# Batch 1's self attention moved among batch 0's head groups, and the split of weights re-dealt between GpSimd and VectorE

## The edit

The events of batch 1's self attention no longer come after those of batch 0 but among them. The self attention's value projection of batch 0 moves into cross group 7. Each of the 8 cross groups has three low halves of probabilities; VectorE makes three of the 24 (the last one of groups 1, 3 and 7) instead of six (of groups 0 to 5). Twelve weight pieces instead of nine are split in the attention stage: low halves of 6 on GpSimd, 6 on VectorE. The 12 of the mixture stage are all made by VectorE, two before each update; GpSimd has nothing left to do there.

```diff
-M_PIECES = {"at": range(0, 3 * 3), "ex1": range(3 * 3, 3 * E1)}
+M_PIECES = {"at": range(0, 3 * 4), "ex1": range(3 * 4, 3 * E1)}
+M_LOW_BY = ["pool" if j < 6 else "dve" for j in range(3 * E1)]
...
         if e >= M_STAGED:
-            sp.wait_ge(core.m_low, 3 * (e - M_STAGED + 1))
+            wait_low(core, sp, 3 * (e - M_STAGED + 1))
...
+def wait_low(core, eng, n):
+
+    for by in ("pool", "dve"):
+        after(eng, core.m_low[by], M_LOW_BY[:n].count(by))
...
-            (6, 1): [("sxr", 0, 0)], (6, 3): [("sx", 0, 0), ("cnorm", 1, 0)], (7, 1): [("sqk", 0, 0)],
-            (7, 3): [("sturn", 0, 0), ("chT", 1, 0)],
-            (8, 2): [("shalf", 0, 0)],
-            (8, 3): [("sq1T", 0, 0), ("skT", 0, 0), ("cnorm", 1, 1), ("smax", 0, 0), ("skT", 0, 1), ("sq1T", 0, 1),
-                     ("chT", 1, 1), ("cwo", 1, 0), ("cwo", 1, 1), ("sln", 1, 0), ("smax", 0, 1), ("sv", 0, 0), ("sq2T", 0, 0),
-                     ("sq1T", 0, 2)]}
+            (6, 1): [("sxr", 0, 0)], (6, 3): [("sx", 0, 0), ("cnorm", 1, 0)], (7, 1): [("sqk", 0, 0), ("sv", 0, 0)],
+            (7, 3): [("sturn", 0, 0), ("chT", 1, 0)], (8, 2): [("shalf", 0, 0)],
+            (8, 3): [("sq1T", 0, 0), ("skT", 0, 0), ("cnorm", 1, 1), ("chT", 1, 1), ("cwo", 1, 0), ("cwo", 1, 1)]}
...
-    fill = {0: [("sxr", 1, 0)], 1: [("sx", 1, 0)], 2: [("sqk", 1, 0)]}
-    for c in range(H1 // HG):
-        order += first(c, "sst") + first(c + 2, "smax") + first(c + 1, "sq2T") + first(c - 1, "spv") + first(c + 3, "sq1T")
-        order += fill.get(c, [])
-    order += [("sturn", 1, 0), ("spv", 0, 3), ("shalf", 1, 0), ("sout", 0, 0), ("sq1T", 1, 0), ("skT", 1, 0), ("shT", 0, 0),
-              ("smax", 1, 0), ("skT", 1, 1), ("sq1T", 1, 1), ("sv", 1, 0), ("smax", 1, 1), ("sq2T", 1, 0), ("sq1T", 1, 2)]
...
-    for c in range(H1 // HG + 1):
-        order += second(c, "sst") + second(c + 2, "smax") + second(c + 1, "sq2T") + second(c - 1, "spv") + second(c + 3, "sq1T")
-        order += fill.get(c, [])
+    order += [("sln", 1, 0), ("smax", 0, 0), ("sq1T", 0, 1), ("sxr", 1, 0), ("skT", 0, 1), ("sx", 1, 0), ("smax", 0, 1),
+              ("sq2T", 0, 0), ("sq1T", 0, 2), ("sqk", 1, 0), ("sst", 0, 0), ("smax", 0, 2), ("sq2T", 0, 1), ("sv", 1, 0),
+              ("sturn", 1, 0), ("sst", 0, 1), ("sq2T", 0, 2), ("shalf", 1, 0), ("sq1T", 0, 3), ("smax", 0, 3), ("spv", 0, 0),
+              ("sq1T", 1, 0), ("skT", 1, 0), ("sst", 0, 2), ("sq2T", 0, 3), ("smax", 1, 0), ("skT", 1, 1), ("spv", 0, 1),
+              ("sq2T", 1, 0), ("sq1T", 1, 1), ("sst", 0, 3), ("smax", 1, 1), ("spv", 0, 2), ("sst", 1, 0), ("sq2T", 1, 1),
...
+              ("sst", 1, 3), ("spv", 1, 1), ("shn", 0, 0), ("spv", 1, 2), ("srouter", 0, 0), ("spv", 1, 3), ("sout", 1, 0),
+              ("shT", 1, 0), ("swo", 1, 0), ("swo", 1, 1), ("shn", 1, 0), ("srouter", 1, 0)]
...
-M_HIGHS_AFTER = {("cx", 1, 0): 5, ("chigh", 0, 5): 1, ("chigh", 0, 11): 1, ("sq2T", 0, 1): 1, ("sq2T", 0, 2): 1}
-M_LOWS_AFTER = {("cq1T", 0, 0): 4, ("clow", 0, 4): 1, ("clow", 0, 10): 1, ("sxr", 1, 0): 1, ("sturn", 1, 0): 2}
-CLOW_BY = {(g, t): "dve" if t == CT - 1 and g < 6 else "pool" for g in range(B * H1 // HG) for t in range(CT)}
+M_HIGHS_AFTER = {("cx", 1, 0): 5, ("chigh", 0, 5): 1, ("chigh", 0, 11): 1, ("sq2T", 0, 1): 1, ("sq2T", 0, 3): 1,
+                 ("sq2T", 1, 0): 1, ("sq2T", 1, 2): 1, ("sst", 1, 3): 1}
+M_LOWS_AFTER = {"pool": {("cq1T", 0, 0): 4, ("clow", 0, 4): 1, ("clow", 0, 10): 1},
+                "dve": {("sq1T", 0, 3): 2, ("smax", 1, 3): 2, ("sout", 1, 0): 2}}
+CLOW_BY = {(g, t): "dve" if t == CT - 1 and g in (1, 3, 7) else "pool" for g in range(B * H1 // HG) for t in range(CT)}
...
-            @block.gpsimd
-            def _(pool):
-                pool.wait_ge(dve_step, CHOICE_STEPS)
-                for j in M_PIECES["ex1"]:
-                    mixture_low(core, pool, j)
-
...
                     if e >= 1:
+                        for j in M_PIECES["ex1"][2 * (e - 1):2 * e]:
+                            mixture_low(core, dve, j)
                         update(e - 1)
...
-                    pe.wait_ge(core.m_low, 3 * e + 2)
+                    wait_low(core, pe, 3 * e + 2)
```

More of the change, by code:

```diff
@@ L1100, in _ @@
                 pe.transpose(placeb[0:S, BE:2 * BE], taken[:], idr).then_inc(place_written, 1)
-CHOICE_STEPS = 21
 ARRAYS_AFTER = [13, 17, 21, 25]
@@ L1366, in mixture_low @@
     eng.tensor_tensor(core.m_split[e][:, 1, n, :], core.m_staged[:, e % M_STAGED, n, :], core.m_split[e][:, 0, n, :],
-                      ALU.subtract).then_inc(core.m_low, 1)
+                      ALU.subtract).then_inc(core.m_low[M_LOW_BY[j]], 1)
 def attention_order():
@@ L1397, in attention_order @@
         order += of(g + 3, "cq1T") + of(g - 1, "cpv", HG, 3) + fill.get((g, 3), [])
[L1399 to L1403, removed]
-    fill = {0: [("sxr", 1, 0)], 1: [("sx", 1, 0)], 2: [("sqk", 1, 0)]}
-    for c in range(H1 // HG):
-        order += first(c, "sst") + first(c + 2, "smax") + first(c + 1, "sq2T") + first(c - 1, "spv") + first(c + 3, "sq1T")
-        order += fill.get(c, [])
-    order += [("sturn", 1, 0), ("spv", 0, 3), ("shalf", 1, 0), ("sout", 0, 0), ("sq1T", 1, 0), ("skT", 1, 0), ("shT", 0, 0),
-              ("smax", 1, 0), ("skT", 1, 1), ("sq1T", 1, 1), ("sv", 1, 0), ("smax", 1, 1), ("sq2T", 1, 0), ("sq1T", 1, 2)]
-    fill = {0: [("swo", 0, 0), ("swo", 0, 1)], 2: [("shn", 0, 0)], 3: [("srouter", 0, 0)],
-            4: [("sout", 1, 0), ("shT", 1, 0), ("swo", 1, 0), ("swo", 1, 1), ("shn", 1, 0), ("srouter", 1, 0)]}
-    for c in range(H1 // HG + 1):
-        order += second(c, "sst") + second(c + 2, "smax") + second(c + 1, "sq2T") + second(c - 1, "spv") + second(c + 3, "sq1T")
-        order += fill.get(c, [])
+    order += [("sln", 1, 0), ("smax", 0, 0), ("sq1T", 0, 1), ("sxr", 1, 0), ("skT", 0, 1), ("sx", 1, 0), ("smax", 0, 1),
[3 more added lines that the diff above has]
+              ("sq2T", 1, 0), ("sq1T", 1, 1), ("sst", 0, 3), ("smax", 1, 1), ("spv", 0, 2), ("sst", 1, 0), ("sq2T", 1, 1),
+              ("sq1T", 1, 2), ("smax", 1, 2), ("spv", 0, 3), ("sst", 1, 1), ("sout", 0, 0), ("sq2T", 1, 2), ("sq1T", 1, 3),
+              ("smax", 1, 3), ("shT", 0, 0), ("sst", 1, 2), ("spv", 1, 0), ("swo", 0, 0), ("swo", 0, 1), ("sq2T", 1, 3),
+              ("sst", 1, 3), ("spv", 1, 1), ("shn", 0, 0), ("spv", 1, 2), ("srouter", 0, 0), ("spv", 1, 3), ("sout", 1, 0),
+              ("shT", 1, 0), ("swo", 1, 0), ("swo", 1, 1), ("shn", 1, 0), ("srouter", 1, 0)]
     return order
@@ L1565, in _ @@
                 pool.memset(sv[:, :, :, HD1:VW], 1.0).then_inc(ones_made, 1)
-                lows = iter(M_PIECES["at"])
+                lows = iter(j for j in M_PIECES["at"] if M_LOW_BY[j] == "pool")
                 for what, b, j in ATTENTION:
@@ L1572, in _ @@
                         pool.tensor_tensor(spower[:, b, :], spower[:, b, :], core.half[0:S, 0:2], ALU.pow).then_inc(s_power, 1)
[L1573 to L1576, removed]
                     if what == "shn":
@@ L1579, in _ @@
                         pool.tensor_tensor(hrr[:, b:b + 1], hss[:, b:b + 1], core.half[0:S, 0:1], ALU.pow).then_inc(hrr_ready, 1)
-                    for n in range(M_LOWS_AFTER.get((what, b, j), 0)):
+                    for n in range(M_LOWS_AFTER["pool"].get((what, b, j), 0)):
                         mixture_low(core, pool, next(lows))
@@ L1591, in _ @@
                 dve.tensor_scalar(bo[:], core.row("bo1"), core.gate[0:S, 1:2], None, ALU.mult).then_inc(const, 1)
+                lows = iter(j for j in M_PIECES["at"] if M_LOW_BY[j] == "dve")
                 for what, b, j in ATTENTION:
@@ L1742, in _ @@
                         dve.tensor_copy(core.logits[:, b, :], bank_of("srouter", b)[0:S, 0:E1]).then_inc(router_read, 1)
+                    for n in range(M_LOWS_AFTER["dve"].get((what, b, j), 0)):
+                        mixture_low(core, dve, next(lows))
             @block.scalar
@@ L2122, in outputs @@
                 def outputs(e):
-                    pe.wait_ge(core.m_low, 3 * e + 3)
+                    wait_low(core, pe, 3 * e + 3)
                     pe.wait_ge(lo_ready, FC * (e + 1))
@@ L2162, in build @@
             place_mixture(core, keep, M_PIECES["at"].stop // 3)
-            core.m_high, core.m_low = signal("m_high"), signal("m_low")
+            core.m_high, core.m_low = signal("m_high"), {by: signal(f"m_low_{by}") for by in ("pool", "dve")}
             with core.xa1_stack:
```

## The program it belongs to

```python
x = x + tanh(g_xattn[0]) * L0_xattn(ctx, layernorm(x), mask)
x = x + tanh(g_ffn[0]) * L0_ffn(layernorm(x))                 # 16 experts, capacity 64
x = x + tanh(g_xattn[1]) * L1_xattn(layernorm(x), ctx, ctx)   # 16 heads of 16
x = x + tanh(g_ffn[1]) * L1_ffn(layernorm(x))

# L1_ffn
h = x + attention(rmsnorm(x, attn_norm_w))                    # rope, causal, 16 heads of 16
def moe_ffn(x):                                               # x = rmsnorm(h, ffn_norm_w)
    probs = softmax(x @ router_w)
    topv, topi = top_k(probs, 2); topv = topv / sum(topv)
    h1 = einsum("th,ehi->eti", x, w1); h3 = einsum("th,ehi->eti", x, w3)
    ye = einsum("eti,eih->eth", silu(h1) * h3, w2)
    return einsum("te,eth->th", combine, ye)
out = h + moe_ffn(rmsnorm(h, ffn_norm_w))
```

## Where the time went without the edit

| | us |
|---|---|
| median of 3 runs | 390.94 (390.29 to 407.45) |
| profiled execution, own time | 391.17 |
| its span, slowest core | 389.4 |
| TensorE matmul busy | 327.1 (84%) |
| VectorE busy | 238.1 (61%) |
| ScalarE busy | 196.8 (51%) |
| GpSimd busy | 164.0 (42%) |
| low halves of m_split on GpSimd, 24 | 51.9 |
| low halves of the cross attention's probabilities on GpSimd, 18 | 19.0 |

### Its profile

One profiled execution on the slowest core, in us unless ns is written; L12 is line 12 of the kernel. 1 busy time (PEld: TensorE's weight loads), 2 busy tenths in 40 slices (PEclk: granted clock), 3 DMA queues, 4 the chain that ended last, 5 costly groups with the idle time before them and its releaser, 6 DMA issues. The chain is left out here.

```text
span 389.4 us, 7631 instructions; the slowest of 8 cores (386.6 to 389.4 us)
## 1 busy us (share of the span) xinstructions
PE 327.1 (84%) x2827; PEld 263.7 (68%) x2827; DVE 238.1 (61%) x509; ACT 196.8 (51%) x451; POOL 164.0 (42%) x101
## 2 busy tenths in 40 slices
PE   0988987598499999999999478898698949699996
PEld 0444755465398888898888335665576828699996
DVE  3477774636945465376451358987544526988975
ACT  2276763122265746566473174856354406465561
POOL 2000060400187497696770046856234000756541
PEclk9999999655599999999999857989688957999999
DMA  5999300880036999999995034050000500143500
GB/s 137 251 340 273 109 2 0 212 279 3 0 109 165 295 299 293 340 307 311 347 304 175 1 110 163 0 163 2 2 1 1 163 0 2 35 150 142 164 2 24
DMA packets 37036, 55.25 MB, mean 142 GB/s; under 512 B 2666, under 2 KB 27656, under 8 KB 36872
## 3 DMA queue, kind: packets, MB, share of 16 engines
q1 hardware_dynamic: 36472, 54.53, 46.2%
q10 hardware_dynamic: 528, 0.24, 0.2%
HBM read 53.38 MB, written 0.23 MB: 138 GB/s over the span
## 5 line engine op out<-in xcount | busy, mean ns | idle before, releaser
L775 POOL TENSOR_TENSOR w_first<-w_staged,w_first 128x1024 f16<-128x1024 f32 x32 | 69.1, 2182 | 57.0 <-ACT w_first L766 57.0
L1366 POOL TENSOR_TENSOR m_split<-w_staged,m_split 128x1024 f16<-128x1024 f32 x24 | 51.9, 2173 | 41.4 <-ACT m_split L1359 18.9
L1296 PE MATMUL ex_yb<-w_second,ex_h 128*128 128x256 f32 x256 | 59.2, 384 | 0.3 <-DVE ex_yf L1187 0.3
L1296 PEld LDWEIGHTS ex_yb<-w_second,ex_h 128*128 128x128 f32 x256 | 47.4, 190 | 6.3 <-issue 0.5
L1284 PE MATMUL ex_hid<-ex_xT,w_first 128*128 128x128 f16 x768 | 47.3, 223 | 0.9 <-ACT ex_xT L1228 0.8
L1284 PEld LDWEIGHTS ex_hid<-ex_xT,w_first 128*128 128x128 f16 x768 | 44.7, 100 | 3.6 <-issue 3.2
L1241 ACT ACTIVATE ex_h<-ex_hid,b 128x128 f32<-128x128 f32 x128 | 36.5, 368 | 17.6 <-PE ex_hid L1284 17.6
L1192 DVE SCALAR_TENSOR_TENSOR ex_y<-ex_yf,ex_slot_gate,ex_y 128x256 f16<-128x256 f32 x16 | 31.0, 1937 | 9.3 <-ACT ex_y L1255 9.3
L2048 DVE TENSOR_TENSOR ex_split<-ex_p,ex_split 128x224 f16<-128x224 f32 x32 | 31.8, 995 | 0.2 <-ACT ex_split L2090 0.2
L1187 DVE TENSOR_TENSOR ex_yf<-ex_yb,b 128x256 f32<-128x256 f32 x16 | 6.8, 425 | 40.1 <-PE ex_yb L1296 40.1
L2117 PE MATMUL ex_z<-hT,m_split 128*128 128x224 f16 x192 | 24.8, 268 | 3.2 <-DVE ex_p L2043 3.2
(11 more groups left out here) (342 smaller groups left out, 667.4 us busy)
## 6 DMA issues: line engine op xcount, KB each, us to landing
w_staged<-in_w SPq DMA_DIRECT2D x16, 1024.0 KB, 15.4
w_second<-in_w SPq DMA_DIRECT2D x16, 1024.0 KB, 13.6
w_staged<-in_m_w SPq DMA_DIRECT2D x24, 512.0 KB, 6.2
b<-in_b SPq DMA_DIRECT2D x1, 2048.0 KB, 11.0
xa_wl<-in_w0l SPq DMA_DIRECT2D x1, 768.0 KB, 14.2
k<-khi SPq DMA_DIRECT2D x16, 46.9 KB, 7.4
ctx<-in_ctx SPq DMA_DIRECT2D x2, 281.2 KB
rows<-in_rows SPq DMA_DIRECT2D x1, 544.5 KB, 14.8
```

Source lines behind the costliest of these rows:

```text
L775: eng.tensor_tensor(core.w_first[:, e % RING, 1, at], core.w_staged[:, e % STAGES, at], core.w_first[:, e % RING, 0, at], ALU.subtract).th ...
L1296: last = pe.matmul(yb[0:SLOTS, 0:D], h[:, e % 2, f, :], core.w_second[:, e % RING, f * D:(f + 1) * D], start=(f == 0), stop=(f == FC - 1))
L1366: eng.tensor_tensor(core.m_split[e][:, 1, n, :], core.m_staged[:, e % M_STAGED, n, :], core.m_split[e][:, 0, n, :], ALU.subtract).then_inc ...
```

## Forecast, written ahead of the run

TensorE was taken to run almost back to back in self attention and to limit the mixture from 335.69 us, a VectorE chain before that. 390.9 - 3 - 4 = 383.9 us, stated as 384.5, range 380.0 to 390.0.

## Timing with the edit

Slower: a run takes 4.0% more time than it did.

The kernel became slower: 407.82 us median (407.3 to 411.93) against 391.0, which is 1.043 times the time. Without the executions in which one of the chip's two dies as a whole ran slower, the ratio is 1.0399, with a 95% interval of 1.0341 to 1.0458. In the traces the cores had differed by 2.8 us at most (386.6 to 389.4 us); they now differ by 12.8 us (392.7 to 405.5 us), and the slowest sets the time. This is no matter of the one trace: in each of the six executions on record the fastest core took 392.6 to 395.4 us and the slowest 403.7 to 410.1 us.

The account below looks back on a forecast made before the run.

Parts of the forecast that it names:

- 3 us less in the attention: Attention stage: gains of 4.5 us from merging batch 1's self attention, 1.5 us given back; minus 3 us.
- 4 us less in the mixture: Mixture: minus 3.3 us for VectorE's update and ex_split, minus 0.7 us for the wait on GpSimd's m_split; minus 4 us.
- a gain of 1 us in the attention: Self attention: TensorE's granted clock, 0.76, 0.73 and 0.95 from 270 us before, was to give 1 us.
- 1.5 us of short gaps: Self attention: merging batch 1's events removes no matmul but fills TensorE's short waits, 1.5 us less.
- The cross groups: Cross groups: VectorE, 9.74 and 9.86 of 10 us busy, loses four low halves for one taken; 1 us less.
- the wait for the last low half: Self attention: TensorE's 2.60 us wait for GpSimd's low half of the last cross group, 1 us less.
- Weight pieces on VectorE in the attention: Attention: 128x1024 low halves on VectorE and three more high halves on ScalarE give back 1.5 us.
- VectorE without GpSimd: Mixture chain: x_tokens update from 2.73 to about 0.9 us, ex_split from 1.82 to 0.30 us; minus 3.3 us.
- Late loads: Mixture: loads released by VectorE's weight pieces need 6.2 us to land; ScalarE is held, just short of holding TensorE.
- The strongest way to the other side: Late mixture loads stop TensorE some 3 us twice, clock drops, low halves obstruct attention: about 400 us; slower by over 2% 0.05.

## Looking back

### Why the prediction was wrong

The forecast was 384.5 us, 3 us less in the attention and 4 us less in the mixture; the kernel took 407.82 us, outside the range of 380 to 390 us.

**Main cause.** The attention stage, forecast at 3 us less, took 16.2 us more on the slowest core (114.9 against 98.7 us), most of it for TensorE's clock. In the merged order TensorE waits 2.47 us for one step, as batch 1's rotation and halves stand ahead of batch 0's last queries on VectorE. Its granted clock then falls to 1.2 GHz, and on four of the eight cores it stays there to the stage's end (0.50 on the slowest core, from 296 to 336 us). With that wait filled by 11 matmuls whose result is not used, the clock stayed at 1.00 up to the serial tail on all eight cores. From the wait's end to the end of the stage then took 29.2 to 30.4 us, in place of 41.3 us on the slowest core: by this estimate about 12 of its 16.2 us. The kernel went from 1.043 to 1.011 times the time before (medians). The merged order alone, with the old deal of weights, already cost 4.2%. The other 4 us or so are not taken apart. Seven cores had one more fall of the clock, at a wait of 1.09 us (264 us on the slowest core), and reached the end of the long wait 73.6 to 75.3 us into the stage, against 72.3 us on the core without it; what brings that fall on is open.

**The step that failed.** The prediction gave the clock as a gain of 1 us in the attention, without a reason beyond "it can only fill gaps". It added up gaps and never walked the new list on VectorE, where the merge puts batch 1's chain in front of batch 0's. So it did not see that a gap of 2.47 us opens; it priced a fall of the clock only in its slower case, behind the mixture's loads. The profile before had the pattern: a 2.60 us wait near 273 us and a mean clock of 0.76 and 0.73 after it; there the clock came back at about 286 us on core 2 (matmuls of 448 columns took 0.58 us at 283.16 us and 0.35 us at 285.94 us). The Trainium skill, page "TensorE: Matmul & The Clock Gate", Part 1, says "the default state is throttled, and activity releases the throttle"; by that rule filling the wait should help even with useless matmuls, and the traces agree (1.00 with the wait filled, 0.50 without). Why four cores of the change stayed low and four came back is not explained by any run here.

**Gaps.** The forecast took 1.5 us of short gaps to be gained in the attention. No core shows them as a gain: with the wait filled, the merged order with the old deal of weights took 99.5 to 103.8 us, about 0.15 us of it by the added matmuls, against 98.3 to 98.8 us before. Earlier falls of the clock are in that difference, so the gaps alone have no measured size.

**The cross groups and the wait for the last low half.** Each was forecast at 1 us less, and both went about so. Batch 0's self attention began 42.7 to 43.2 us into the stage, against 43.6 to 44.1 us before, and the wait for the last group's low half fell from 2.60 to 1.4 us (it is now VectorE's).

**Weight pieces on VectorE in the attention.** Forecast at plus 1.5 us together with ScalarE's three more high halves. With the new deal of weights in the old order the stage took 102.0 to 102.9 us, 3.2 to 4.6 us more: there the term was too small by a factor of two to three, and the kernel became 1.0% slower. In the merged order with the wait filled the pieces show no cost: 99.7 to 103.4 us with six of them on VectorE, 99.5 to 103.8 us with none (on two chips).

**VectorE without GpSimd.** The forecast was that VectorE's x_tokens update and ex_split become short once GpSimd no longer works beside them. Right: the update took 0.76 us (about 0.9 forecast, 2.73 before), and no ex_split took over 0.39 us (1.90 us the longest before). With the merged order alone, where GpSimd still makes the low halves in the mixture, the update took 2.71 us. The Trainium skill, page "GPSIMD Engine Reference", "Specifications", says that GpSimd shares its SBUF interfaces with VectorE, with contention for VectorE instructions of two SBUF inputs; both instructions are of that kind, and this trace agrees.

**Late loads.** The prediction said that ScalarE would be held by the weight loads in the mixture, "but just short of holding TensorE". That step failed too. The prediction took the median of 6.2 us for a load to land; an expert has three, issued one after the other by the same queue, all three must be there, and the last took 7.08 and 6.83 us from its issue. ScalarE waited 4.96 and 4.26 us, and TensorE 1.58 and 1.26 us for Silu and more for the product behind it. The mixture took 66.4 to 69.4 us in place of 68.3 to 68.9. With the loads released one expert earlier it took 64.7 to 65.2 us: the 4 us of the forecast were there, and the late loads gave 1 to 5 us of them back. The filled wait and the earlier loads together were not run.

**The strongest way to the other side** named a clock that falls after waits, low halves in VectorE's way and about 400 us. A clock that falls after a wait was the outcome, but it hung the fall on the mixture's loads, and gave slower a chance of 0.05 only. The mixture's clock stayed at 1.00 through both load waits on core 7.

### What to carry to other kernels

When two chains are merged into one in-order list, walk the list on each engine and look for the longest new wait of TensorE, not for the sum of the gaps: here one wait of 2.5 us cost another 10 to 12 us on the cores where the clock did not come back. If that wait can't be removed, filling it with matmuls whose result is thrown away can be cheaper than the wait; here they added about 0.15 us. And issue the loads that an in-order engine will ask for early enough for the last of the group to land, as that engine holds everything behind it.

### What was not expected of the hardware

- At the lower level TensorE can look 95% busy (9.47 of 10 us from 300 to 320 us on core 7) and still not be granted the higher one for 40 us, while core 1, with the same program, came back after 4 us. What makes the two differ was not tested: the program and the wait are the same, the times at which they reach it are not. With eight cores, some core always met the bad case: in each of the change's six executions on record at least three cores took over 402 us.
- The kernel before took 391.0, 400.01 and 408.64 us on three chips. In the traces of the experiments the expert stage already differs: the mean granted clock of core 2 from 120 to 210 us was 1.00 in the trace before, 0.92 for the merged order alone and 0.85 for the same with the wait filled, which ran on the third chip.
